# Splitting a pixel buffer's load by chunks around the spreading transfers

**Trace summary.** One profiled execution on the slowest core, in us unless ns is written; L12 is line 12 of the kernel. 1 busy time (PEld: TensorE's weight loads), 2 busy tenths in 40 slices (PEclk: granted clock), 3 DMA queues, 4 the chain that ended last, 5 costly groups with the idle time before them and its releaser, 6 DMA issues.

```text
span 900.2 us, 23485 instructions
## 1 busy us (share of the span) xinstructions
PE 849.0 (94%) x9144; PEld 354.6 (39%) x9144; DVE 724.7 (81%) x1189; ACT 494.1 (55%) x782; POOL 524.5 (58%) x387
## 2 busy tenths in 40 slices
PE   4799999999999999999999999798999999999996
PEld 1234334334334334334334334355344444444442
DVE  5688888788788788788788788894878878778775
ACT  3555455455445545545545556455756666666662
POOL 2799989989999999999989993200212112111110
PEclk9999999999999999999999999898999999999999
DMA  9578888988988887987987965200000000000000
GB/s 358 179 196 231 241 279 227 249 275 226 249 275 224 254 274 216 254 279 224 250 278 224 251 185 137 52 2 2 1 12 13 24 13 13 24 12 13 24 13 35
DMA packets 49057, 141.60 MB, mean 157 GB/s; under 512 B 5441, under 2 KB 5441, under 8 KB 40769
## 3 DMA queue, kind: packets, MB, share of 16 engines
q1 hardware_dynamic: 48960, 140.21, 52.6%
HBM read 68.88 MB, written 4.19 MB: 81 GB/s over the span
## 4 chain that ended last, share of the span: by engine, by line
PE 45%; POOL 23%; issue 13%; DMA 8%; SPq 5%; DVE 4%; ACT 1%; POOLq 1%; DVEq 0%
DMA sb_arena<-x 7%; PE ring L948 6%; POOL sb_prodv L596 5%; PE ring L1207 4%; POOL sb_rows L502 4%; SPq L539 4%; PE ring L1177 4%; PE bank_ms L920 3%; PE bank_ms L1219 3%; POOL sb_wgt L589 3%; POOL sb_score L578 3%; POOL sb_wgt L584 3%; POOL sb_rows L504 2%; PE qp L1162 2%; PE qp L987 2%
## 5 line engine op out<-in xcount | busy, mean ns | idle before, releaser
L948 PE MATMUL ring<-sb_arena,sb_wqkv 64*64 64x512 f32 x2048 | 255.1, 601 | 5.2 <-DVE sb_prodv L1380 3.8
L1349 DVE TENSOR_TENSOR sb_prodk<-ring,sb_qbuf 128x1024 f32<-128x1024 f32 x128 | 153.3, 1220 | 18.5 <-PE ring L948 15.3
L645 POOL TENSOR_TENSOR sb_parts_q<-sb_arena,sb_const 128x512 fp32r<-128x512 f32 x15 | 15.6, 1041 | 247.4 <-DVE sb_arena L1585 194.3
L497 POOL TENSOR_TENSOR sb_rows<-sb_arena 128x2048 f32<-128x2048 f32 x31 | 141.9, 4576 | 28.0 <-DMA sb_arena<-x 27.8
L1380 DVE TENSOR_TENSOR sb_prodv<-ring,sb_wbc 128x1024 f32<-128x1024 f32 x128 | 150.9, 1201 | 1.9 <-issue 1.9
L689 ACT ACTIVATE sb_xsq<-sb_arena 128x2048 f32<-128x2048 f32 x64 | 118.4, 1896 | 3.6 <-DMA sb_arena<-x 3.6
L987 PEld LDWEIGHTS qp<-sb_prodv,sb_tok_w 64*64 64x64 f32 x3072 | 89.0, 133 | 71.2 <-POOL sb_prodv L596 33.7
L948 PEld LDWEIGHTS ring<-sb_arena,sb_wqkv 64*64 64x64 f32 x2048 | 65.7, 132 | 119.0 <-issue 93.9
L987 PE MATMUL qp<-sb_prodv,sb_tok_w 64*64 64x128 f32 x3072 | 101.9, 271 | 10.5 <-POOL sb_prodv L596 8.7
L596 POOL TENSOR_TENSOR sb_prodv<-sb_prodv 128x256 f32<-128x256 f32 x128 | 93.2, 741 | 11.0 <-DVE sb_prodv L1380 11.0
L660 ACT ACTIVATE sb_means<-sb_sum 128x256 f32<-128x256 f32 x32 | 13.3, 416 | 117.1 <-POOL sb_sum L507 115.0
(11 more groups left out here) (248 smaller groups left out, 1448.2 us busy)
## 6 DMA issues: line engine op xcount, KB each, us to landing
sb_arena<-x SPq DMA_DIRECT2D x64, 1024.0 KB, 8.6
sb_wbc<-sb_wgt SPq DMA_DIRECT2D x256, 256.0 KB, 4.9
out<-sb_arena SPq DMA_DIRECT2D x16, 256.0 KB, 2.0
sb_rest_w<-rest_w SPq DMA_DIRECT2D x1, 950.5 KB, 22.6
sb_const<-const SPq DMA_DIRECT2D x1, 264.5 KB, 3.1
sb_tok_w<-tok_w SPq DMA_DIRECT2D x1, 260.5 KB, 3.0
sb_const<-const SPq DMA_DIRECT2D x1, 256.0 KB, 22.8
```

The source lines that it names most:

```text
L497: eng.tensor_tensor(rows[:, :, :, :], pix[:, :, 0:8], pix[:, :, 8:16], ALU.add).then_inc(sum8_ready, 1)
L948: mm = pe.matmul(ring[slot][C * half:C * half + C, i, :], image_block(w, i), x[C * i:C * i + C, m, half, c], start=True, stop=True)
L1349: dve.tensor_tensor(by_pixel(prodk[:, c]), by_pixel(ring[c % 2][:, :, :]), q[:, :, None, :].to_broadcast([P, 2, N_PIX, G32]), ALU.mult).th ...
```

**Old kernel.**

- time, median of 3 (range): 903.9 us (899.05 to 904.35)
- the profiled execution's own time: 902.04 us
- its span in the trace: 900.2 us
- busy TensorE / VectorE / ScalarE / GpSimd: 849.0 / 724.7 / 494.1 / 524.5 us
- pixel loads: transfers, KB each, median to landing: 64, 1024.0 KB, 8.6 us
- spreading: transfers, KB each, median to landing: 256, 256.0 KB, 4.9 us

**Computes.**

```python
x = features.reshape(b, c, h, s, w, s)
reduce_feats = x.mean((3, 5)).reshape(b, c, hw).transpose(0, 2, 1)
unf = x.transpose(0, 1, 2, 4, 3, 5).reshape(b, c, hw, n).transpose(0, 2, 3, 1)
q = _ln(reduce_feats, ln_q_w, ln_q_b) @ Wq.T
q = q.reshape(b, hw, num_heads, d).transpose(0, 2, 1, 3)
kv = _ln(unf, ln_kv_w, ln_kv_b) @ Wkv.T
kv = kv.reshape(b, hw, n, 2, num_heads, d).transpose(3, 0, 4, 1, 2, 5)
k, v = (kv[0], kv[1])
attn = jax.nn.softmax(jnp.einsum('bhpd,bhpnd->bhpn', q * scale, k), axis=-1)
aggre = jnp.einsum('bhpn,bhpnd->bhpd', attn, v)
aggre = aggre.transpose(0, 2, 1, 3).reshape(b, hw, c)
h = reduce_feats + aggre @ proj_w.T + proj_b
...
h = _layernorm(h + state_space(h))
h = _layernorm(h + experts(h))
```

**Change tried.** The first four loads stay as they were. Each later one is issued as two transfers of 1 MB by chunks: chunks 0 and 2 of both halves ahead of the next unit's spreading, chunks 1 and 3 behind it. The first waits for two of the four values of the old unit, the second for all four. Each half load raises the buffer's semaphore by 16, so the readers' waits are the same. A transfer of before has one piece of 8 KB for each partition; one of after has four pieces of 2 KB for each partition.

```diff
             def load(u):
 
                 m = u % NF
-                sp.wait_ge(values_mm, count((u - NF) * NC + NC))
                 for b in range(2):
                     sp.dma_start(x[:, m, b].rearrange("p c n -> p (c n)"),
                                  t["x"][u][:, b * (PX // 2):(b + 1) * (PX // 2)]
                                  ).then_inc(x_first_half if isinstance(u, int) and u == 0 and b == 0 else x_in[m], 16)
+
+            def load_chunks(u, first):
+
+                m = u % NF
+                sp.wait_ge(values_mm, (u - NF) * NC + 2 * (first + 1))
+                sp.dma_start(x[:, m, :, first::2, :], t["x"][u].rearrange("p (b c n) -> p b c n", b=2, c=NC)[:, :, first::2, :]
+                             ).then_inc(x_in[m], 16)
...
             for n in range(UNITS):
+                if n + NF < UNITS:
+                    load_chunks(n + NF, 0)
                 if n + 1 < UNITS:
                     spread_weights(n + 1)
                 if n + NF < UNITS:
-                    load(n + NF)
+                    load_chunks(n + NF, 1)
```

**Outcome.** New time over old: 0.9953, so close to no change.

After the change the kernel takes 897.7 us (median of 20 executions, 896.57 to 900.40), before it 903.2 us (20 executions, 899.05 to 906.23). The ratio is 0.9953 with a 95% interval of 0.9941 to 0.9965: 4.2 us faster, with 3.2 to 5.3 us in the interval. The plain medians differ by 5.5 us; what follows goes by the ratio. The profiled execution after the change took 897.0 us, its span is 895.2 us. The scatter became smaller too: 18 of the 20 executions after the change lie within 2 us of each other.

What follows compares the result with a forecast made beforehand. The prediction took GpSimd to bound the steady stage, held up by the pixel load in most units. Removing 9.5 us of waits, less 1 to 3 us coming back, gave 903.9 - 7.5 = 896.4, about 896 us, range 888 to 907.

Steps and rivals of the forecast that it cites:

- The pixel load was on GpSimd's path: Steady stage: the load sets the pace by half a microsecond in most units; 9.5 us in 19 waits.
- GpSimd's only wait of note: Steady stage: GpSimd has almost no idle time, and its only waits of note are for the pixel load.
- The first half finds room ahead of the spreading, and the spreading is not late: Half load (1 MB) goes into the previous load's end and the gap; spreading starts about when it did.
- The gap: Stretch ahead of the spreading, about 1.6 us, where the transfer engines are busy for only 0.22 of the time.
- Pieces of 2 KB cost at most half a microsecond for each load: Pixel loads: four 2 KB pieces replace each 8 KB piece, adding at most half a microsecond, which the gap holds.
- The rival of the prediction: Loads: 2 KB pieces at 257 GB/s take 7.8 us, not 5.0; spreading late, about 925 us; slower by over 1%: 0.14.
- Of the 9.5 us of waits, 1 to 3 us come back: Steady stage: the 9.5 us of GpSimd's load waits go; 1 to 3 us return as TensorE and VectorE are nearly full.
- the discount for TensorE and VectorE: Steady stage: 1 to 3 us of the removed 9.5 us return because both engines are nearly full too.
- GpSimd's own chain sets the pace: Steady stage: where the load is in time, GpSimd's chain sets the pace; one unit starts 16.36 us later.

**Why the prediction was right, and what came back.**

The direction and the wait that would go were right; what its going is worth was set too large. The forecast was 7.5 us, measured were 4.2 us (3.2 to 5.3). In what follows a unit is a pair of images, the spreading is the eight transfers that bring a unit's weights to all partitions, and the pixel squares are TensorE's sums of squared pixels, once a unit, whose starts mark the units.

**The pixel load was on GpSimd's path: right.** GpSimd waited 9.5 us in 19 waits for the load from 100 to 560 us. With half of each load issued ahead of the spreading it waits not once there. With the loads in the same pieces but both halves behind the spreading again, the waits came back at 14.9 us, and the kernel took 906.4 us beside 901.7: the early issue, not the cut, brings the gain. That the load was GpSimd's only wait of note was wrong: in the same stretch it waited 23.6 us in 27 waits for VectorE's score maximum, 14.0 us of them in the running stage, and these waits took up most of what the load gave back (31.8 us afterwards).

**The first half finds room ahead of the spreading, and the spreading is not late: right.** The gap had little to take: the transfer engines were busy for 0.22 of the time in it, and afterwards for 0.35. Most of the first half moves right behind the second half of the load before. The first transfer of the spreading starts 5.6 us behind the pixel squares in both traces (304.94 - 299.32 and 303.34 - 297.74), and in neither does VectorE wait for it.

**Pieces of 2 KB cost at most half a microsecond for each load: slightly too low.** The transfer queue's busy time rose from 473.5 us (52.6% of the span of 900.2) to 491.5 us (54.9% of 895.2), 18.0 us over 28 loads, 0.64 us for each. Off the path no cost shows (with the change the kernel is as fast as with loads of an eighth of the bytes); on it, the cut alone made the kernel slower by 0.50% (0.27 to 0.73%). The rival of the prediction, pieces of 2 KB loading at the spreading's pace with 2.8 us more for each load, was far off; its 925 us does not follow from its terms either, as 1 us in 27 units makes 931 us from 903.9, or 923 from 896.4. The Trainium skill, in "DMA: Bandwidth & Descriptors", section Specifications, puts the size below which a transfer leaves line rate at 512 bytes; by that rule 2 KB and 8 KB should be alike, and the traces differ from it: 350 to 366 GB/s in pieces of 2 KB against 376 to 410 in pieces of 8 KB.

**Of the 9.5 us of waits, 1 to 3 us come back: the step that was mis-sized.** More came back: of 9.5 us of waits, 4.2 were gained and 5.3 were not. The main cause of the measured outcome is that the kernel goes from one limit to another that lies just below: before, the ring of spreading, load and GpSimd's additions let a unit take 16.89 us in one trace and 16.94 in another; afterwards TensorE's own loop takes 16.80 us in both. That is 2.3 and 3.6 us over 24 units, and at the last pixel squares the kernel was 2.4 and 5.3 us ahead (1.5 of the 5.3 stood there before the first of the 24). TensorE's loop has a slot between the keys of the last chunk and the scores, where it must wait for VectorE's product of those keys anyway. A late GpSimd only pushed a projection, TensorE's work on GpSimd's sums, into that slot: its wait of 0.41 us in one unit cost 0.11. From 100 to 500 us TensorE's wait for GpSimd fell from 6.0 us to nothing and its wait for VectorE rose from 2.5 to 9.8. Two runs show that the limit is TensorE's loop. With loads of an eighth of the bytes the kernel took 897.0 us and 16.80 us a unit, no better than with the change. With 0.87 us a unit of TensorE's work left out, the kernel after the change fell to 883.0 us, and the kernel before it only to 896.5: with that limit out of the way, the change is worth 13.5 us.

What failed in the reasoning: the waits of an engine that is not alone on the path were added up as if each were worth its length, and the discount for TensorE and VectorE was guessed. The prediction held that where the load is in time GpSimd's own chain sets the pace, and read it from one unit in which GpSimd started again after 16.36 us. GpSimd can run at that pace (16.31 us a unit once TensorE has less to do), but the units did not: in all 24 counted units of either trace of before the pixel squares came at least 16.77 us apart, as TensorE's loop holds them. The traces of before had the number: many units already took 16.78 us, so 16.89 - 16.78 = 0.11 us a unit, some 3 us over 28 units, was to be had by the first trace, and 16.94 - 16.78 = 0.16 us, 4.5 us, by the second. The measured 4.2 us lies between. That the forecast of 7.5 us was no further off rests on the guessed discount.

**The rest of the span: not foreseen, and not the change's.** The first pair of spans differed by 5.0 us, of which only 2.4 lay in the pixel stage. The other 2.6 us were TensorE's clock: from 616 to 632 us it was granted 0.79 of full speed in the trace before and 1.00 in the one after, and one interval there took 13.17 us in place of 10.55. In a second pair it was 0.89 in both, and the time from the last pixel squares to the end was 363.9 us in both. The Trainium skill, in "TensorE: Matmul & The Clock Gate", section What's actually happening, says that the clock gate's count runs freely and is not restarted by the kernel; by that rule the level in one and the same gap varies between executions, and the four traces agree: 0.79 and 0.89 for the kernel before, 1.00 and 0.89 after the change. Over many executions of the kernel before, the clock moves the time by as much as half the change does: of 22 executions measured beside the experiments, the seven with a mean clock of 0.995 took 900.6 us on the mean, and the seven with 0.991 took 902.6. The eight executions with 0.995 after the change took 897.9 us, 2.7 us less, though measured at another time. So a part of the 4.2 us, some 1.5 us by this comparison, may be the clock's and not the change's; this stays open.

**What to carry to other kernels.**

A wait that the profile shows on a busy engine is not what its removal brings: here 9.5 us of waits brought 4.2 us. Before adding waits up, look for the shortest time that the loop already takes in many of its units: that is the next limit, and mean less shortest, times the units, is the gain to expect. It gives 3 to 4.5 us here. In the kernel before with TensorE's work cut, it gives (16.82 - 16.30) x 28 = 14.6 us, where the change was worth 13.5.

When a buffer is freed in parts, its reload can be issued in parts too, ahead of traffic that is not ready yet; here that made the kernel about 1% faster than the same small pieces issued late, and 0.5% faster than large pieces issued late.

To learn what a removed wait is worth in itself, take work off the engine that sets the pace, in both kernels, and compare.

**What the runs showed of the hardware that was not expected.**

Loading 2 MB as 1024 pieces of 2 KB in place of 256 pieces of 8 KB occupied the transfer engines for 0.64 us longer (0.49 us with both halves behind the spreading), where the forecast, from the stores' 91 GB/s at a share of 0.24, allowed half a microsecond. The scatter of the units follows what is on the path: single units took 16.77 to 17.85 us while the load was there and 16.77 to 16.89 us when it was not.
